# A graph network kernel: the two passes of each dense stage become one loop, with weights centred on the chip, the variance on ScalarE and the bias on TensorE

### What is the reference?

```python
def _layernorm(x, axis=-1, eps=1e-05):
    m = jnp.mean(x, axis=axis, keepdims=True)
    v = jnp.var(x, axis=axis, keepdims=True)
    return (x - m) / jnp.sqrt(v + eps)

# x: (6250, 256) float32; 100000 edges src, dst; edge_weight
def _L0_gnn_ref(x, edge_index, W0, b0, g0, beta0, W1, b1, g1, beta1):
    def _gnn_layer(x, row, col, W, b, g, beta):
        n = x.shape[0]
        neigh = x[col]
        agg = jax.ops.segment_sum(neigh, row, num_segments=n)
        deg = jax.ops.segment_sum(jnp.ones((row.shape[0],), x.dtype), row, num_segments=n)
        deg = jnp.maximum(deg, 1.0)[:, None]
        h = (x + agg / deg) @ W.T + b
        mu = jnp.mean(h, axis=-1, keepdims=True)
        var = jnp.mean(jnp.square(h - mu), axis=-1, keepdims=True)
        hn = (h - mu) * jax.lax.rsqrt(var + EPS) * g + beta
        return jax.nn.silu(hn)
    x = _gnn_layer(x, row, col, W0, b0, g0, beta0)
    return _gnn_layer(x, row, col, W1, b1, g1, beta1)

def _L1_gnn_ref(node_states, edge_src, edge_dst, edge_weight, W_self, b_self, W_msg, b_msg, ln_gamma, ln_beta):
    gathered = edge_weight[:, None] * node_states[edge_src]
    aggregate = jax.ops.segment_sum(gathered, edge_dst, num_segments=n)
    updated = node_states @ W_self.T + b_self + aggregate @ W_msg.T + b_msg
    mean = jnp.mean(updated, axis=-1, keepdims=True)
    var = jnp.var(updated, axis=-1, keepdims=True)
    normed = (updated - mean) * jax.lax.rsqrt(var + 1e-05) * ln_gamma + ln_beta
    return jax.nn.gelu(normed, approximate=False)

x = x + _L0_gnn_ref(_layernorm(x), ...)   # two dense stages
x = x + _L0_ffn_ref(_layernorm(x), ...)   # 8 experts, top 2, 256 -> 1024 -> 256
x = x + _L1_gnn_ref(_layernorm(x), ...)   # the third dense stage
x = x + _L1_ffn_ref(_layernorm(x), ...)   # half of the rows, 256 -> 1024 -> 256
```

### Which lines change?

- The weights `wT` and four bias rows are centred once in `sum0` by ScalarE: the sum of each row of a weight block (over its 256 output columns) is taken with `accum_out`, multiplied by -1/256 and added. A product with centred weights has mean zero, so no mean is taken and none is subtracted.
- The bias enters PSUM by a matmul of a row of ones with the bias row; in `gnn2` the own term `xb` enters by a matmul with the identity.
- The variance is taken by ScalarE as `Square` with scale 1/16 and `accum_out`; the root is taken for seven tiles at a time.
- Both halves run in one loop that is written out tile by tile: a tile is scaled 9 tiles after its product, activated one later, summed with the residual two more later.
- The scatters are shared out as 72, 96 and 616 instead of 98, 98 and 588.

```diff
--- before.py
+++ after.py
@@ -727,7 +727,7 @@
     return eng.snap(register, min_val=1, max_val=most)
 
 
-def sum_over_edges(p, source, order, weighted, table, own=None):
+def sum_over_edges(p, source, order, weighted, table, own=None, centre=()):
 
 
 
@@ -752,6 +752,9 @@
         s_added = [s(f"s_added{j}") for j in range(HALF)]
         s_ready, s_built, s_onehot, s_sum = s("s_ready"), s("s_built"), s("s_onehot"), s("s_sum")
         s_landed, s_free = s("s_landed"), s("s_free")
+        if centre:
+            middle = p.sb("middle", [P, len(centre)], F32, ctx)
+            s_totals, s_middle, s_centred = s("s_totals"), s("s_middle"), s("s_centred")
         if own is not None:
             own_rhs, own_biases = own
             own_row, own_flip = p.sb("own_row", [P, 2, D], F32, ctx), p.sb("own_flip", [P, 2, D], F32, ctx)
@@ -852,6 +855,17 @@
                 act.wait_ge(s_placed, 1)
                 clear(early, at)
 
+            for n, columns_of in enumerate(centre):
+                nc.scalar.activation(columns_of, columns_of, ACT.Copy, accum_out=middle[:, n:n + 1]).then_inc(s_totals, 1)
+            if centre:
+                act.wait_ge(s_totals, len(centre))
+                nc.scalar.activation(middle[:], middle[:], ACT.Copy, scale=-1.0 / D).then_inc(s_middle, 1)
+                act.wait_ge(s_middle, 1)
+            for n, columns_of in enumerate(centre):
+                nc.scalar.activation(columns_of, columns_of, ACT.Identity, bias=middle[:, n:n + 1]).then_inc(s_centred, 1)
+            if centre:
+                act.wait_ge(s_centred, len(centre))
+
             def step(i, owns):
                 for h in range(GROUPS):
                     q = h // 2
@@ -1260,45 +1274,119 @@
             pool.wait_ge(self.s_sent[h], sent[h])
 
 
+
+FEW, MOST = 72, 168
+
+
 def second_scatter(p, ctx):
     return Scatter(p, ctx, p.table1, p.addr1, p.rec1)
 
 
+BANKS, FLIPS, PUTS = 4, 2, 4
+SCALE_LAG, ACTIVE_LAG, SUM_LAG = 9, 10, 12
+
+
 def gnn_dense(p, wk, mean_of_edges, row_bias, gamma, beta, func, residual, copy, scatters, left=None):
-
-
 
 
     nc, v = p.nc, p.nc.vector
     with ExitStack() as ctx:
-        deg = p.sb("g_deg", [P, NT], F32, ctx)
-        norm, norm2 = RowNorm(p, ctx), left or RowNorm(p, ctx)
-
-        def put(t, slots):
-            a, x = flat(p.acc[:, bass.ds(t, 1), 0:D]), flat(p.xb[:, bass.ds(t, 1), :])
-            if mean_of_edges:
-                return [v.scalar_tensor_tensor(out=slots[0], in0=a, scalar=deg[:, bass.ds(t, 1)], in1=x,
-                                               op0=ALU.mult, op1=ALU.add)]
-            return [v.tensor_copy(slots[0], a)]
-
-        def take(t, psum):
-            plus = row_bias[:] if mean_of_edges else flat(p.xb[:, bass.ds(t, 1), :])
-            return v.tensor_tensor(flat(p.acc[:, bass.ds(t, 1), 0:D]), psum[:, 0:D], plus, ALU.add)
-
-        def then(t):
-            return norm.take(flat(p.acc[:, bass.ds(t, 1), 0:D]), t)
-
-        pr = Project(p, ctx, [[p.wT[:, wk, kb, :] for kb in range(KB)]], D, put, take, then)
-
-        old, scaled = pr.slots[:, :, 0, :], pr.flip[:, :, 0:D]
-        active, centered = p.sb("g_active", [P, U, D], F32, ctx), p.sb("g_centered", [P, U, D], F32, ctx)
+        deg, std = p.sb("g_deg", [P, NT], F32, ctx), p.sb("g_std", [P, NT], F32, ctx)
+        norm2 = left or RowNorm(p, ctx)
+        flip, scaled = p.sb("g_flip", [P, U, D], F32, ctx), p.sb("g_scaled", [P, U, D], F32, ctx)
+        assert D == 16 * 16
+        squares = p.sb("g_squares", [P, 2, D], F32, ctx)
+        mixed = p.sb("g_mixed", [P, U, D], F32, ctx) if mean_of_edges else None
+        if residual is not None:
+            active, old = p.sb("g_active", [P, U, D], F32, ctx), p.sb("g_old", [P, U, D], F32, ctx)
+        ps_flip = [p.ps(f"g_psflip{i}", [P, 512], ctx) for i in range(BANKS)]
+        ps_out = [p.ps(f"g_psout{i}", [P, 512], ctx) for i in range(BANKS)]
         s = lambda name: p.sem("g_" + name, ctx)
-        s_dve, s_scaled, s_active = s("s_dve"), s("s_scaled"), s("s_active")
-        s_summed, s_centered, s_copy = s("s_summed"), s("s_centered"), s("s_copy")
+        s_dve, s_put, s_flip, s_copied, s_out, s_square = (
+            s(x) for x in ("s_dve", "s_put", "s_flip", "s_copied", "s_out", "s_square"))
+        s_taken, s_std, s_rstd, s_scaled, s_active, s_summed, s_copy = (
+            s(x) for x in ("s_taken", "s_std", "s_rstd", "s_scaled", "s_active", "s_summed", "s_copy"))
         s_old = [s(f"s_old{u}") for u in range(U)]
         if scatters is not None:
             scatter = second_scatter(p, ctx)
         block = ctx.enter_context(nc.Block())
+
+        def group(g):
+            return slice(U * g, U * g + U)
+
+        def at_step(n, lag):
+            return 0 <= n - lag < NT
+
+        @block.tensor
+        def _(pe):
+            def turn(t):
+                rows_in = mixed[:, t % U, :] if mean_of_edges else p.acc[:, t, 0:D]
+                if mean_of_edges:
+                    pe.wait_ge(s_put, t + 1)
+                if t >= BANKS:
+                    pe.wait_ge(s_copied, t - BANKS + 1)
+                for kb in range(KB):
+                    last = nc.tensor.transpose(ps_flip[t % BANKS][:, kb * P:(kb + 1) * P], rows_in[:, kb * P:(kb + 1) * P],
+                                               p.ident[:])
+                last.then_inc(s_flip, 1)
+
+            for t in range(FLIPS):
+                turn(t)
+            for t in range(NT):
+                if t + FLIPS < NT:
+                    turn(t + FLIPS)
+                out = ps_out[t % BANKS][:, 0:D]
+                if t >= BANKS:
+                    pe.wait_ge(s_taken, t - BANKS + 1)
+                if mean_of_edges:
+                    nc.tensor.matmul(out, p.ones[0:1, :], row_bias[0:1, :], start=True, stop=False)
+                else:
+                    nc.tensor.matmul(out, p.ident[:], p.xb[:, t, :], start=True, stop=False)
+                pe.wait_ge(s_copied, t + 1)
+                for kb in range(KB):
+                    last = nc.tensor.matmul(out, flip[:, t % U, kb * P:(kb + 1) * P], p.wT[:, wk, kb, :], start=False,
+                                            stop=(kb == KB - 1))
+                last.then_inc(s_out, 1)
+
+        @block.scalar
+        def _(act):
+            def keep(t):
+                act.wait_ge(s_flip, t + 1)
+                if t >= U:
+                    act.wait_ge(s_out, t - U + 1)
+                nc.scalar.activation(flip[:, t % U, :], ps_flip[t % BANKS][:, 0:D], ACT.Copy).then_inc(s_copied, 1)
+
+            for t in range(FLIPS):
+                keep(t)
+            for n in range(NT + ACTIVE_LAG):
+                if n + FLIPS < NT:
+                    keep(n + FLIPS)
+                if n < NT:
+                    act.wait_ge(s_out, n + 1)
+                    if n >= 2:
+                        act.wait_ge(s_square, n - 1)
+                    nc.scalar.activation(squares[:, n % 2, :], ps_out[n % BANKS][:, 0:D], ACT.Square, scale=1.0 / 16,
+                                         accum_out=std[:, n:n + 1]).then_inc(s_square, 1)
+                if at_step(n, ACTIVE_LAG):
+                    t = n - ACTIVE_LAG
+                    act.wait_ge(s_scaled, t + 1)
+                    if residual is None:
+                        out = p.xb[:, t, :]
+                    else:
+                        out = active[:, t % U, :]
+                        if t >= U:
+                            act.wait_ge(s_summed, t - U + 1)
+                    nc.scalar.activation(out, scaled[:, t % U, :], func).then_inc(s_active, 1)
+                if n < NT and n % U == U - 1:
+                    act.wait_ge(s_square, n + 1)
+                    nc.scalar.activation(std[:, group(n // U)], std[:, group(n // U)], ACT.Sqrt,
+                                         bias=p.eps[:, 0:1]).then_inc(s_std, 1)
+            if residual is not None:
+                norm2.root(act)
+                if left is None:
+                    norm2.apply_rest(act, p.acc, p.xb)
+                else:
+                    act.wait_ge(norm2.s_shift, 1)
 
         @block.vector
         def _(dve):
@@ -1306,70 +1394,48 @@
             if mean_of_edges:
                 c.link(v.tensor_scalar(deg[:], p.acc[:, :, D], 1.0, None, ALU.max))
                 c.link(v.reciprocal(deg[:], deg[:]))
-            pr.dve(dve, c)
-            norm.finish(dve, c)
-
-
-
-            def center(t, u):
-                v.scalar_tensor_tensor(out=centered[:, u, :], in0=flat(p.acc[:, bass.ds(t, 1), 0:D]),
-                                       scalar=norm.mean[:, bass.ds(t, 1)], in1=gamma[:], op0=ALU.subtract,
-                                       op1=ALU.mult).then_inc(s_centered, 1)
-
-            def scale(t, u):
-                dve.wait_ge(s_centered, t + 1)
-                v.scalar_tensor_tensor(out=scaled[:, u, :], in0=centered[:, u, :], scalar=norm.rstd[:, bass.ds(t, 1)],
```

(112 more changed lines are left out.)

### What did one profiled run look like?

The page is one execution under the profiler, slowest core; times in us unless marked ns, Lnnn a source line. Parts: engine busy times, 40 slices in busy tenths (PEclk is TensorE's granted clock), DMA queues, the critical chain, the costliest instruction groups (busy, mean ns, idle before and its releaser), DMA issues. The chain is left out here.

```text
span 5653.5 us, 63577 instructions
## 1 busy us (share of the span) xinstructions
PE 3513.9 (62%) x13693; PEld 2653.1 (47%) x13694; DVE 2817.4 (50%) x6837; ACT 831.7 (15%) x2066; POOL 3756.6 (66%) x3797
## 2 busy tenths in 40 slices
PE   6597455555562656656731699999155666667059
PEld 2254344444451444444531588888134444445047
DVE  9986444444465444444682011111465555566941
ACT  0296000000011000000141122222110000001412
POOL 3777677777767777777645777774667777774121
PEclk8798677777786677777855899999578787787579
DMA  4210233333313333333211322322433333332520
GB/s 175 51 15 0 71 102 103 103 103 104 103 43 97 103 103 104 103 103 104 57 46 71 108 68 64 97 64 64 151 115 98 99 99 99 101 100 60 163 88 18
DMA packets 290129, 497.38 MB, mean 88 GB/s; under 512 B 99253, under 2 KB 182880, under 8 KB 290048
## 3 DMA queue, kind: packets, MB, share of 16 engines
q0 software_dynamic: 163264, 345.19, 21.6%
q1 hardware_dynamic: 125696, 150.28, 8.2%
q10 hardware_dynamic: 1088, 1.05, 0.1%
HBM read 487.50 MB, written 92.89 MB: 103 GB/s over the span
## 5 line engine op out<-in xcount | busy, mean ns | idle before, releaser
L956 PE MATMUL sum_sums<-sum_got,sum_onehot 128*128 x4992 | 1708.4, 511 | 1311.6 <-SPq L108 894.1
L956 PEld LDWEIGHTS sum_sums<-sum_got,sum_onehot 128*128 128x128 f32 x4992 | 1265.0, 262 | 1735.0 <-issue 1481.1
L888 POOL DMA_INDIRECT sum_got<-xn,edge_row x1568 | 1559.0, 994 | 514.8 <-issue 476.9
L1118 DVE TENSOR_TENSOR acc<-acc,sum_sums 128x257 f32 (+1 forms) x2496 | 1053.3, 422 | 1423.0 <-PE sum_sums L956 1086.0
L1256 POOL DMA_INDIRECT table<-rec,addr x784 | 776.9, 991 | 278.2 <-issue 252.3
L888 POOL DMA_INDIRECT sum_got<-h,edge_row x784 | 756.9, 965 | 249.6 <-issue 238.6
L1256 POOL DMA_INDIRECT table<-sort_rec,sort_addr x392 | 393.1, 1003 | 199.9 <-issue 119.2
L1075 DVE TENSOR_TENSOR sum_onehot<-iota,edge_local 128x512 f32<-128x512 f32 x636 | 435.8, 686 | 21.9 <-PEq L2246 21.9
L1763 PE MATMUL moe_f_ps_y<-xb,moe_f_hT 128*128 128x256 f32 x1792 | 428.7, 382 | 0.0
L1747 PE MATMUL moe_f_ps_h<-moe_f_xT,xb 128*128 128x256 f32 x1792 | 425.4, 381 | 0.0
L1828 DVE TENSOR_TENSOR moe_f_y<-moe_f_ps_y,moe_b 128x256 f32<-128x256 f32 x112 | 42.3, 420 | 704.9 <-PE moe_f_ps_y L1763 704.9
(11 more groups left out here) (481 smaller groups left out, 3166.4 us busy)
## 6 DMA issues: line engine op xcount, KB each, us to landing
xb<-in_L_ffn_W SPq DMA_DIRECT2D x112, 1024.0 KB
sum_got<-xn,edge_row POOLq DMA_INDIRECT x1568, 2.7
moe_in<-acc SPq DMA_DIRECT2D x28, 512.0 KB, 7.7
moe_f_xin<-moe_in SPq DMA_DIRECT2D x56, 256.0 KB, 2.9
moe_out<-moe_f_y SPq DMA_DIRECT2D x56, 256.0 KB
xn<-xb SPq DMA_DIRECT2D x14, 896.0 KB
table<-rec,addr POOLq DMA_INDIRECT x784, 2.2
sum_got<-h,edge_row POOLq DMA_INDIRECT x784, 2.7
```

The lines of the kernel that those rows point to most:

```text
L888: pool.indirect_dma_start(got[:, c % SU, 0:D], None, source, bass.IndirectOffsetOnAxis(ap=p.edge_row[:, c:c + 1], axis=0)).then_inc(s_got[ ...
L956: mm = nc.tensor.matmul(sums[k % 2][j], onehot[:, (k % QUARTERS) * HALF + j, :], flat(got[:, bass.ds(where[n % PLAN], 1), :]), start=True, ...
L1118: v.tensor_tensor(a, a, sums[k % 2][j], ALU.add).then_inc(s_added[j], 1)
```

### How long did it take before?

| | |
|---|---|
| time, median of 3 runs | 5646.12 us (5644.48 to 5647.44) |
| the profiled execution | 5655.51 us, span 5653.5 us |
| granted TensorE clock, mean | 0.785 of full |
| gnn0 (first instruction of the stage to the first of sum1) | 1625.6 to 1766.0 us |
| gnn1 (to the first of route) | 2775.7 to 2924.5 us |
| gnn2 (to the first of half) | 5186.9 to 5322.4 us |
| busy: PE, DVE, ACT, POOL | 3513.9, 2817.4, 831.7, 3756.6 us |

### Faster or slower?

The edit cost 1.3% of the run time.

The changed kernel takes 5717.26 us (5710.95 to 5723.48, 6 runs) against 5644.62 us of the kernel before: a ratio of 1.013, 95% interval 1.0117 to 1.0143. It is 72.6 us slower, where 5568 us were forecast.

What follows compares the result with a forecast made beforehand. VectorE was taken to bound the second and third dense stages, GpSimd's scatters the first. Savings of 37, 13 and 35 us sum to 85, giving 5561; likely ScalarE-TensorE waits made it 5568 us, range 5540 to 5602.

Steps and rivals of the forecast that it cites:

- TensorE's time for a tile: Merged loop of the dense stages: a third wide matmul adds two records of 0.26 us to 1.12, making 1.65 us.
- The third stage: Third dense stage (gnn2): 83 us of tiles, 12 drain and 6 start make 101 us, 35 less.
- ScalarE's square with the readout of its sum: ScalarE's work per tile in the dense stages: estimated at 0.45 us, a copy plus the sum's readout.
- The first two stages: gnn0: dense part 95 us, scatters make 103, 37 less; gnn1: dense part 126, scatters make 135, 13 less.
- The 98 scatters of the first stage: GpSimd in gnn0 of the kernel before: 144.1 us in all, 1.47 us each, setting the stage's end.
- the 28 more scatters: Scatters moved to the expert stage: 1.3 us each, 36 us, hidden as TensorE works some 80 us past the last.
- Centring the weights: ScalarE work beside the gathers, claimed to be hidden.
- The danger that was named: Square not sharing the activation's table: 2.57 us more ScalarE per tile, three stages about 220 us each, near 5880; slower 0.05.

### Why was the prediction wrong?

**The cause.** The changed kernel is 73 us slower because its bias product, one row of ones times the bias row, uses one of the 128 rows of TensorE's array, and with it TensorE's granted clock stays at 0.50 (1.2 GHz) from the start to the end of both graph stages that have it. A tile takes 3.57 us there, and between the first and the last tiles the trace shows TensorE busy without a gap. With the same bias product over 128 rows, and nothing else changed, the clock is 1.00 (2.4 GHz) and the kernel takes 5572.9 instead of 5717.3 us, 1.3% less than the kernel before. The reverse was shown too: with the one-row product added to the kernel before, its first passes fell to 0.50 and 3.57 us a tile and the kernel took 5865.9 us; with a 128-row product added instead the clock was 1.00 and the kernel took 5668.1 us. The waits at the change of rows are not the cause: with 64 rows for the bias every record and wait was as long as with one row while the clock was at half, 3.58 us a tile, and the clock still rose, 20 us into the first stage and 24 us into the second; with 32 rows it never did.

The records don't tell such a product from a full one: the number of columns and the instructions' kind were the same, and the trace counts a one-row product as busy for as long as a full one. The Trainium skill, "TensorE: Matmul & The Clock Gate", section "Why this matters for your kernels", says that a product of 32 rows takes the same time as one of 128; the records agree, with a median of 710 ns for 32 rows and for one row, beside a mean of 675 ns for 128 rows at half clock. The Trainium skill, "TensorE: Matmul & The Clock Gate", section "What's actually happening", ties the clock to how busy the engine has been. The records don't show such a tie here: they fill 140 of 140 us and the clock is at its lower level. As the ends of matmul records are modelled, they can't say how busy the array itself was. Busy time in the records is not a sign that the clock will be granted.

**The step that failed: TensorE's time for a tile.** The forecast put it at 1.65 us, 1.12 us and two more records of 0.26 us for the bias product, all from records of 128 rows at a clock of 0.96, and it said nothing of the clock. That is right for 128 rows: 1.50 us in the kernel before with such a product added, about 1.6 us in the third dense stage. For one row it was 3.57 us. Of the excess of 3.57 - 1.50 = 2.07 us, 1.50 is the same work at half the clock, and the other 0.57 goes with waits of the weight loads around the product whose number of rows differs; the waits there are 0.33 and 0.65 us. The Trainium skill, "TensorEngine Tiling (Array Packing)", section "Key Properties", says that a change of the array's tiling mode drains the engine. The waits at each change of rows, 0.17 and 0.33 us with 64 rows at full clock, would fit that; no record here shows the mode.

**How the loss adds up.** The two profiled executions differ by 70.2 us, the medians by 72.6. By the timelines, the first dense stage grew by 49.4 us, the second by 56.6, and the third, whose own term comes in by a product of 128 rows, shrank by 34.4; all else took 1.4 us less. With 128 rows for the bias the three stages take 106.6, 144.9 and 101.0 us where before they took 140.4, 148.8 and 135.5: 72.2 us less, as the medians say (5643.6 - 5572.9 = 70.7).

**The third stage came out as forecast.** 83 us of tiles, a drain of 12 and 6 of start and statistics were forecast, 101 us; it took 101.1, and TensorE's last tile was done after 82. (The tiles' share had been put at 83 us where 49 tiles of 1.65 us make 81; the slip is small.) ScalarE's square with the readout of its sum, estimated at 0.45 us, took 0.48. TensorE, ScalarE and VectorE are busy 79, 72 and 74 of 101 us in this stage, so merging the two passes did what it was worth where the clock held.

**The first two stages, even at full clock, were mis-sized by 4 and 10 us.** They were put at 103 and 135 us; with 128 rows they take 106.6 and 144.9. GpSimd's scatters of edge records set both ends, as forecast, but two errors met. The 98 scatters of the first stage in the kernel before were read as 144.1 us, which holds 14.8 us of idle time before the first, so their pace was (144.1 - 14.8) / 98 = 1.32 and not 1.47 us; with 128 rows for the bias it was 1.33. And from the end of the last scatter to the next stage there are some 10 us (1755.6 to 1766.0 us in the kernel before, 2874.6 to 2884.7 with 128 rows) that the sum did not have. In the first stage the two partly cancel, by luck: 72 scatters took 96 us and not 102, and 10 us followed. In the second stage 96 scatters at 1.40 us make 134 us, and with these 10 us it takes 145 and gains 4 us, not 13.

**What hid as forecast.** The expert stage took the 28 more scatters: from the second dense stage's end to the third's start 2262.4 us before, 2259.1 after. Centring the weights took ScalarE about 12 us beside the gathers, and the first dense stage began no later (1621.2 us against 1625.6, and 1617 to 1621 us in the other runs).

**The danger that was named was another.** A table load for every tile was put forward as the way to slower. ScalarE loaded 13 tables in the first dense stage, two for seven tiles, so squaring shares a table with the activation and with the copy. The real danger stood in the diff as an operand of one row.

**What stays open.** Why the clock stays down with 1 or 32 rows and rises with 64 was not separated from how much of each tile such a product takes; a shorter one-row product in these stages was not tried. Both kernels have one-row products elsewhere, and there the clock is not held at half. In the third layer's sum over edges such a product stands among many of 128 rows, at a clock of 0.79 to 0.84 in the stretches read. In the expert stage one, of another type (f16) and 512 columns, comes once in some 15 us, beside 1.2 of every 3.57 us in the two slow stages, and the clock is full for 815 us. The group of these products in the changed kernel (minimum, median and maximum ns), and the stage by engine:

```profile
L1814 PE MATMUL moe_f_ps_y<-tile_of x56: 384/384/385, 3271.9 to 4081.4; 1*128 1x512 f16 x56
```
```profile
3270.00:4085.00 815.00, 815.00 (x3805) 692.69 (x3804) 95.38 (x218) 185.50 (x442) 586.34 (x603) 1.00 0.24 71
```

So one such product alone doesn't bring the clock down. Whether what counts is its share of the time, its type or its neighbours is open.

### What carries over to other kernels?

A bias by a product of one row of ones is not a cheap product: it takes as long as one of 128 rows, adds waits at each change of the number of rows (0.57 us a tile at half clock), and where it was a third of the tile's time it held the clock at half for everything around it. A rare one, once in some 15 us, did not. If the bias row already lies in all partitions, the identity times these rows gives the same sum, and was worth 144 us here. It has been shown for float32 and for these loops only. When a change adds work to TensorE, look at how many rows each product uses, and read the granted clock of the stretch before anything else when the result comes.

### What did the runs show that was not expected?

- The granted clock of the first dense stage from 1640 us on, by the rows of the bias product: 0.50 with 1, 0.50 with 32, 0.99 with 64, 1.00 with 128; times of the kernel 5717, 5713, 5585 and 5573 us. With 64 rows it rose late, 20 and 24 us into the two stages; with 128 rows 5 us into the first.
- TensorE can be busy in all of 140 us by the records and be granted half of its clock; and with the bias product left out, idle for 9 of 40 us, it was granted 0.87, and in the second stage, idle for 17.5 of 60 us, 1.00.
- A tile with a bias product of 64 rows among products of 128 takes 0.4 us more at full clock, in waits of the weight loads; at half clock the price is 0.57 us, the same with 1, 32 and 64 rows.
- One-row products in the expert stage, one in some 15 us, left the clock at 1.00 for 815 us.
